# The restart pattern of a counting scan in PSUM, the scan in four parts, and offsets read straight from PSUM

**Profile.** The page is one execution under the profiler, slowest core; times in us unless marked ns, Lnnn a source line. Parts: engine busy times, 40 slices in busy tenths (PEclk is TensorE's granted clock), DMA queues, the critical chain, the costliest instruction groups (busy, mean ns, idle before and its releaser), DMA issues. The chain is left out here.

```text
span 3578.0 us, 105531 instructions
## 1 busy us (share of the span) xinstructions
PE 2566.6 (72%) x35364; PEld 2241.6 (63%) x35364; DVE 2735.2 (76%) x5975; ACT 1411.3 (39%) x4105; POOL 2418.5 (68%) x2008
## 2 busy tenths in 40 slices
PE   1566665656666648989989899896677777777872
PEld 0344444444444437888888888885677776777762
DVE  6777777777777767666666666665889999899897
ACT  1444444444444431111111111110566666666662
POOL 3277888777787767777777777774455555555552
PEclk9955555555555558999999999998788888888895
DMA  8343433443434239999999999998566666665662
GB/s 293 126 162 150 155 137 132 162 162 148 156 139 121 100 118 376 395 381 394 395 377 399 366 397 397 369 393 325 191 224 231 213 226 235 223 233 211 227 234 65
DMA packets 228308, 871.04 MB, mean 243 GB/s; under 512 B 89443, under 2 KB 148707, under 8 KB 183074
## 3 DMA queue, kind: packets, MB, share of 16 engines
q1 hardware_dynamic: 167130, 728.90, 54.2%
q10 hardware_dynamic: 9768, 96.89, 6.9%
q0 software_dynamic: 51232, 42.56, 3.8%
HBM read 670.80 MB, written 197.52 MB: 243 GB/s over the span
## 5 line engine op out<-in xcount | busy, mean ns | idle before, releaser
L716 POOL DMA_INDIRECT slot_table<-w_pay,w_slot x1568 | 1825.3, 1164 | 562.1 <-issue 408.3
L1191 PE MATMUL pL<-p_parts,p_adj 128*128 128x144 bf16 x12250 | 821.5, 229 | 86.2 <-DVEq L1241 29.6
L1191 PEld LDWEIGHTS pL<-p_parts,p_adj 128*128 128x128 bf16 x12250 | 797.0, 99 | 107.4 <-issue 106.0
L1012 PE MATMUL pA<-ohk,ohb 128*128 128x98 bf16 x3200 | 342.9, 277 | 404.1 <-DVE ohk L986 328.8
L1540 ACT ACTIVATE h_all<-c_rows,c_ac 128x48 f32<-128x48 f32 x2401 | 561.2, 323 | 83.9 <-DVE c_ac L1510 83.9
L1012 PEld LDWEIGHTS pA<-ohk,ohb 128*128 128x128 bf16 x3200 | 261.1, 134 | 520.7 <-issue 378.8
L1416 POOL TENSOR_TENSOR c_msg<-c_msg 128x637 f32<-128x637 f32 x196 | 232.8, 1188 | 463.3 <-DVE c_msg L1479 463.3
L1039 ACT ACTIVATE adj<-pA 128x392 bf16<-128x392 f32 x800 | 352.7, 493 | 358.5 <-PE pA L1012 352.2
L800 ACT ACTIVATE w_hid<-w_pH,b1c 96x512 f32<-96x512 f32 x196 | 133.8, 683 | 754.5 <-PE w_pH L748 754.2
L1617 PE MATMUL cG<-c_tabp,c_ohT 128*128 128x81 bf16 x7056 | 392.2, 229 | 4.7 <-issue 3.3
L1617 PEld LDWEIGHTS cG<-c_tabp,c_ohT 128*128 128x128 bf16 x7056 | 367.9, 117 | 6.6 <-issue 4.1
(11 more groups left out here) (277 smaller groups left out, 3207.1 us busy)
## 6 DMA issues: line engine op xcount, KB each, us to landing
p_adj<-adj_table SPq DMA_DIRECT2D x250, 1568.0 KB
c_lanes<-lane_table SPq DMA_DIRECT2D x150, 768.0 KB, 6.6
adj_table<-adj ACTq DMA_DIRECT2D x50, 1568.0 KB
c_rows<-slot_table SPq DMA_DIRECT2D x255, 255.0 KB, 4.1
slot_table<-zero SPq DMA_DIRECT2D x42, 1249.5 KB
c_lanes<-lane_table SPq DMA_DIRECT2D x50, 832.0 KB, 4.5
w_attr<-in_edge_attr_dram SPq DMA_DIRECT2D x49, 640.0 KB
slot_table<-w_pay,w_slot POOLq DMA_INDIRECT x1568
```

The lines of the kernel that those rows point to most:

```text
L716: pool.indirect_dma_start(slotT, bass.IndirectOffsetOnAxis(ap=slot[:, t:t + 1], axis=0), pay[:, t, :], None, bounds_check=SLOTS - 1, oob_i ...
L1012: m = nc.tensor.matmul(pA[:, n % 2, j * KG:(j + 1) * KG], ohb[:, b % OB, g * (PT // 2) + j, :], ohk[:, b % OB, g * (PT // 2) + j, :])
L1191: x_ = nc.tensor.matmul(pL[:, half, o * H3:(o + 1) * H3], adj[:, q, n * P:(n + 1) * P], parts[:, n, :, :].rearrange("p t f -> p (t f)"), s ...
```

**Timings so far.**

| what | before |
|---|---|
| median of the runs | 3573.71 us |
| profiled execution, own time | 3579.68 us |
| profiled execution, span | 3578.0 us |
| mean granted TensorE clock | 0.774 |
| PE busy | 2566.6 us (72%) |
| VectorE (DVE) busy | 2735.2 us (76%) |
| ScalarE (ACT) busy | 1411.3 us (39%) |
| GpSimd (POOL) busy | 2418.5 us (68%) |

**Reference program.**

```python
for _ in range(5):                                  # over edges (row, col), loops added
    m = segment_sum(w[:, None] * h[row], col)
    h = 0.2 * m + 0.8 * x
...
gate = silu(edge_attr @ W1.T + b1) @ W2.T + b2      # 200000 x 48
gate = gate + sum(emb[z[src]] * (emb[z[dst]] @ adaptW.T))
msg = gate * h[dst] * (cw * mj)[:, None]
agg = segment_sum(msg, src)
tot = segment_sum(mj, src)
x = h + agg / clip(tot, 1e-8)[:, None]              # then layer norms
```

**Patch.** The restart pattern is written to a PSUM bank `pK` of 512 float32 (16 blocks x 32 edges), in place of 49 x 32 bf16 elements in SBUF. The scan is issued in four parts of 16, 16, 16 and 1 blocks, each reading the same bank; the pattern is zero at the first of 32 edges, so that a part can start from 0. ScalarE's copy of the offsets to bf16 is gone with its semaphore; VectorE waits for the matmul itself and reads `pR` in the two instructions that used `off_b`. The bank is shared with a small row of the setup stage.

```diff
@@ fields @@
-                step(nc.vector.tensor_copy(cont[:, :, :], go_on[:, :].unsqueeze(1).to_broadcast([P, NB, WT])))
+                step(nc.vector.tensor_copy(pK[:, 0:KS * WT].rearrange("p (s j) -> p s j", j=WT), go_on[:, :].unsqueeze(1).to_broadcast([P, KS, WT])))
@@ counts @@
-                flat = lambda a: a[:, :, :].rearrange("p s j -> p (s j)")
-                step(nc.vector.tensor_tensor_scan(flat(run), flat(cont), flat(oh), 0.0, ALU.mult, ALU.add))
+                flat = lambda t, a, b: t[:, a:b, :].rearrange("p s j -> p (s j)")
+                for a in range(0, NB, KS):
+                    b = min(a + KS, NB)
+                    x_ = nc.vector.tensor_tensor_scan(flat(run, a, b), pK[:, 0:(b - a) * WT], flat(oh, a, b), 0.0, ALU.mult, ALU.add)
+                step(x_)
@@ ranks, part 1 @@
-                    dve.wait_ge(s_offb, w + 1)
-                    nc.vector.scalar_tensor_tensor(carry[:, :], off_b[:, :], whole[:, :], run[:, :, WT - 1], ALU.mult, ALU.add)
-                    step(nc.vector.tensor_tensor(rk[:, :, :], off_b[:, :].unsqueeze(2).to_broadcast([P, NB, WT]),
+                    dve.wait_ge(s_off, w + 1)
+                    nc.vector.scalar_tensor_tensor(carry[:, :], pR[:, 0:NB], whole[:, :], run[:, :, WT - 1], ALU.mult, ALU.add)
+                    step(nc.vector.tensor_tensor(rk[:, :, :], pR[:, 0:NB].unsqueeze(2).to_broadcast([P, NB, WT]),
                                                  same[:, :].unsqueeze(1).to_broadcast([P, NB, WT]), ALU.mult))
@@ ScalarE, after turn 4 of a window in adjacency, after turn 2 in propagate @@
-            def act_offsets(act, w):
-
-                act.wait_ge(s_off, w + 1)
-                nc.scalar.activation(off_b[:, :], pR[:, 0:NB], ACT.Copy).then_inc(s_offb, 1)
@@ tiles @@
-            off_b = sb("w_offb", [P, NB], BF16, c)
-            cont = sb("w_cont", [P, NB, WT], BF16, c)
+            pK = ps("w_pK", [P, 512], c=c)
+            KS = 512 // WT
```

More of the change, by code:

```diff
@@ L381, in index_edges @@
                 pair = ew
-                bad_row = ps("bad_row", [1, 512], c=c)
+                bad_row = win.pK
                 pP = ps("pP", [P, 2, 1024], BF16, c)
@@ L500, in _ @@
                         pe.wait_ge(s_bad, 1)
-                        nc.tensor.matmul(bad_row[:, 0:3], ones[:, 0:1], bad[:, :]).then_inc(s_badT, 1)
+                        nc.tensor.matmul(bad_row[0:1, 0:3], ones[:, 0:1], bad[:, :]).then_inc(s_badT, 1)
                     @block.vector
@@ L611, in _ @@
                         dve.wait_ge(s_badT, 1)
-                        nc.vector.tensor_reduce(flags[:, 2:3], bad_row[:, 0:2], AX, ALU.add)
-                        nc.vector.tensor_scalar(flags[:, 0:1], bad_row[:, 2:3], float(E), None, ALU.not_equal)
+                        nc.vector.tensor_reduce(flags[:, 2:3], bad_row[0:1, 0:2], AX, ALU.add)
+                        nc.vector.tensor_scalar(flags[:, 0:1], bad_row[0:1, 2:3], float(E), None, ALU.not_equal)
         def edge_windows(c):
@@ L671, in edge_windows @@
             s_sc = [sem(f"w_sc{q}") for q in range(MC)]
-            s_diag, s_lab, s_tot, s_off, s_offb, s_ch = sem("w_diag"), sem("w_lab"), sem("w_tot"), sem("w_off"), sem("w_offb"), sem("w_ch")
+            s_diag, s_lab, s_tot, s_off, s_ch = sem("w_diag"), sem("w_lab"), sem("w_tot"), sem("w_off"), sem("w_ch")
             s_pe, s_pool, s_sp = sem("w_pe"), sem("w_pool"), sem("w_sp")
@@ L909, in edge_windows @@
             win.io_s, win.rtop, win.dtop, win.pT = io_s, rtop, dtop, pT
-            win.labels, win.act_offsets = labels, act_offsets
-            win.pG, win.pR = pG, pR
+            win.labels = labels
+            win.pG, win.pR, win.pK = pG, pR, pK
             win.load_keys, win.load_attr = load_keys, load_attr
@@ L1052, in parts @@
                                         win.act_parts(act, w, turn // 2)
-                                    if turn == 4:
-                                        win.act_offsets(act, w)
                                 block_out(2 * w + u, u, w, parts)
@@ L1212, in _ @@
                                 win.act_parts(act, w, turn)
-                                if turn == 2:
-                                    win.act_offsets(act, w)
                     @block.vector
```

**Effect.** Run time went down by 2.7%.

The changed kernel takes 3477.83 us (median of eight runs, 3467.89 to 3479.74) against 3573.22 us before (3567.5 to 3581.3): ratio 0.9728, 95% interval 0.9716 to 0.974.

The account below looks back on a forecast made before the run. GpSimd's indirect DMAs were taken to bound the adjacency stage; (3.44 - 0.98) + (2.69 - 0.98) = 4.2 us off each of 23 windows takes 96 us off the path, giving 3478 us, range 3450 to 3530 us.

Parts of the forecast that it names:

- The forecast total: Whole kernel: 23 adjacency windows at GpSimd's pace lose 4.2 us each, 96 us in all, giving 3478 us.
- GpSimd as the pace-setter: Adjacency stage: 32 indirect DMAs make a window of 48.7 us, falling to 44.5 us, still above VectorE's 40.6 us.
- The place of one input decides: Scan and product of offsets and `same`: two SBUF inputs stretch DMAs; one input from PSUM frees GpSimd, 4.2 us a window.
- The sum as two fixed terms: Adjacency window: DMA beside the scan falls from 3.44 to 0.98 us, beside the product from 2.69 to 0.98 us.
- The cut into four parts counted only as three more starts of an instruction: Adjacency scan on VectorE: the cut was counted as three added scan starts, with VectorE's time hardly moving.
- VectorE hardly moves: Adjacency window: VectorE stays near 40.6 us, with the pattern copy at a third of its elements and three more scan starts.
- a scan at half its rate: Adjacency scan reading float32 from PSUM still blocks GpSimd, worst DMA 3.4 us longer, about 3650 us; slower overall: chance 0.03.
- The propagation gives a few microseconds, the convolution nothing: Propagation's 24 windows bring perhaps a few microseconds, DMA engines standing at nine tenths or more; the convolution is untouched.

**Why the prediction was right, and which of its steps were not.**

**The main cause: GpSimd's indirect DMAs are no longer held up by VectorE instructions with two inputs in SBUF.** In the adjacency stage GpSimd sets the pace, 32 indirect DMAs per window. Before, a DMA that met the scan took 3.44 us and one that met the product of offsets and `same` 2.69 us, against 0.98 us undisturbed; afterwards those that start inside the same two computations take 0.98 us. The mean DMA fell from 1217 to 1082 ns, a window from 48.7 to 44.4 us, and the propagation began 100.5 us earlier. The kernel took 3477.83 us for 3573.22.

- *The forecast total, 3478 us from 23 windows of 4.2 us, and GpSimd as the pace-setter.* Right as a total. The window's 4.3 us less and the time agree with it. VectorE still waits 4.5 us a window for GpSimd (8.1 before), so the gain was not cut short by VectorE. That the total came out to the microsecond is luck, as its two terms did not (below).
- *The place of one input decides.* Right. With the pattern in SBUF as float32 and everything else of the changed kernel kept, it took 3493.53 us, 15.7 us more, and DMAs of 1.25 and 1.92 us came back beside the scan. With ScalarE's copy of the offsets and its wait put back but written to PSUM it took 3478.45 us; written to SBUF, 3513.13 us. The hop over ScalarE is thus worth nothing and the place, together with the type (float32 for bf16), 34.7 us. In the propagation, too, VectorE waits as long without the copy: 80.0 us for the matmul where it had waited 81.4 us for the copy.
- *The sum as two fixed terms, 2.46 us for the scan and 1.71 us for the product in each of 23 windows (57 and 39 us).* Here the step failed, though its total held. With the scan alone put back the kernel took 3516.35 us, 38.5 us more and not 57; with the offsets' copy in SBUF alone, 35.3 us more; 73.8 together, not 95.4. How long a DMA is held depends on the moment at which it starts, and each stretch moves the following DMAs. Nor were only two of the 32 stretched: before the change a third took 1.59 us beside a later product of the rank computation, of `rk` and `oh`, and about six per window took 1.2 to 1.45 us beside the short one-hot instructions. These VectorE instructions too have two inputs in SBUF, and the change left them alone. After the change no DMA above 1.45 us is left (5.1 us of stretch per window gone, the third DMA's 0.6 us included, because it now starts at another moment), and 0.9 us more is spent on meetings with one-hots. That the difference, 4.2 us, is what the two terms gave is luck.
- *The cut into four parts counted only as three more starts of an instruction.* This step failed. Undoing the scan as a whole costs 38.5 us; moving only its pattern to SBUF, with the four parts kept, costs 15.7 us. The kernel with the four parts and their shorter pattern thus keeps the other 22.8 us, although both inputs lie in SBUF. The trace shows why the cut can be worth that: GpSimd gets in between two parts, and a DMA is held for the rest of one part, at most 1.2 us, and not for 3.4. The shorter pattern copy (0.42 us for 0.96) and its float32 type were not tested apart from the cut.
- *VectorE hardly moves.* Right, and a scan at half its rate, the prediction's way to 3650 us, did not come: scans 3.56 us for 3.42, the pattern copy 0.68 us for 0.96, busy time 2736.1 us for 2735.2 in all.
- *The propagation gives a few microseconds, the convolution nothing.* Nothing large came of either, as forecast: 1.9 us less in one, 2.9 us more in the other. Whether the propagation gives anything is open, as it lasts between 1121.8 and 1128.4 us in the profiled executions of the six kernels. TensorE waited 9.4 us for VectorE's sums in the propagation instead of 29.6, and the stage kept its length, with the DMA engines at 0.98 and 0.99 of it. That these set its length is an inference that no run tested.

**What to carry to other kernels.**

Where GpSimd issues indirect DMAs back to back and sets the pace, look in the timeline for DMAs far above the usual length and for the VectorE instruction that ends just before them; if it has two inputs in SBUF, put one into PSUM or cut the instruction into parts. Price such stretches from the total of DMA lengths in a stage and not from one collision, because each one shifts the next. Removing the copy on ScalarE was worth nothing in itself here: with it, but into PSUM, the kernel took 3478.45 us.

**What the runs showed of the hardware.**

- A held DMA ends a nearly fixed time after the VectorE instruction that held it: 0.78 us after the scan of 3.42 us, 0.85 us after the product of 1.79 us, about 0.8 us after a scan part of 1.21 us. Its start hardly matters: started 0.06 us before the product or 1.03 us into it, it ended 0.85 us after it (2.69 and 1.61 us). It may want its read early and need the rest of its 0.98 us afterwards; no run tested that.
- GpSimd gets in between back-to-back instructions: with four scans in SBUF no DMA was held over more than one part (1.25 and 1.92 us in place of 3.44).
- A scan costs nearly the same with a float32 input from PSUM as with bf16 from SBUF: 512 elements take 1.20 us with the float32 pattern in PSUM and 1.21 us with it in SBUF, 1568 bf16 elements 3.42 us, which is 2.34, 2.36 and 2.18 ns each. Four back-to-back parts overlap a little, 3.56 us for 1568 elements.
- Writing the 512-element pattern took 0.68 us into PSUM and 0.42 us into SBUF. The 0.27 us were not tested by themselves; the kernel with the faster write was 15.7 us slower in all.
- By the Trainium skill's page "SBUF — State Buffer", section "Who interferes with whom", a probe did not see `tensor_tensor` stall DMA from GpSimd. For the indirect DMAs of this kernel the measurement decides, and it fits the same section's rule on two SBUF inputs: 2.69 us beside a `tensor_tensor` with two SBUF inputs, 0.98 us with one of them in PSUM.
